# Four graph layers on eight cores: unsplit first products, attention vectors off TensorE, norms in halves on VectorE

**Profile.** One profiled execution on the slowest core, in us unless ns is written; L12 is line 12 of the kernel. 1 busy time (PEld: TensorE's weight loads), 2 busy tenths in 40 slices (PEclk: granted clock), 3 DMA queues, 4 the chain that ended last, 5 costly groups with the idle time before them and its releaser, 6 DMA issues.

```text
span 92.0 us, 1590 instructions; the slowest of 8 cores (91.0 to 92.0 us)
## 1 busy us (share of the span) xinstructions
PE 77.0 (84%) x530; PEld 70.9 (77%) x530; DVE 69.7 (76%) x169; ACT 64.8 (70%) x168; POOL 43.1 (47%) x56
## 2 busy tenths in 40 slices
PE   4991699999996989995999956999999999998100
PEld 4980599999995979875899955989998988996000
DVE  1153699999999799999999996323956388799970
ACT  6333528999999999899997664398968640766150
POOL 3000569559895932845637455005007944352350
PEclk9999858999999999999999999999999999999995
DMA  0989999992000000000000000000000000002306
GB/s 8 270 186 305 316 298 322 330 345 79 4 0 4 0 0 7 0 0 0 4 0 0 0 7 0 0 0 0 0 0 0 7 0 0 4 4 110 114 15 216
DMA packets 3753, 6.80 MB, mean 74 GB/s; under 512 B 544, under 2 KB 800, under 8 KB 3744
## 3 DMA queue, kind: packets, MB, share of 16 engines
q1 hardware_dynamic: 3744, 6.69, 23.1%
HBM read 5.64 MB, written 1.05 MB: 73 GB/s over the span
## 4 chain that ended last, share of the span: by engine, by line
PE 34%; DVE 28%; ACT 15%; DMA 7%; POOL 5%; issue 5%; SPq 1%; POOLq 1%; ACTq 0%
PE bank L252 30%; DMA xT_in<-xT_dram 7%; DVE stats L972 6%; ACT X L657 5%; DVE nod_lo L1028 4%; ACT nod_hi L557 2%; DVE X L1051 2%; ACT shift L673 2%; DVE X L1023 2%; PE bank L430 2%; ACT E L586 2%; DVE bank L1046 2%; POOL rstd L814 2%; DVE fea_lo L1018 1%; POOL WB_lo L840 1%
## 5 line engine op out<-in xcount | busy, mean ns | idle before, releaser
L814 POOL TENSOR_TENSOR rstd<-powin,minus_half 128x2 f32<-128x2 f32 x15 | 11.2, 745 | 17.3 <-DVE powin L976 17.1
L657 ACT ACTIVATE X<-X,shift,rstd 128x256 f32<-128x256 f32 x20 | 10.9, 594 | 0.3
L972 DVE BATCH_NORM_STATS2 stats<-X 128x6 f32<-128x512 f32 x14 | 9.9, 710 | 0.3
L557 ACT ACTIVATE fea_hi<-bank 128x512 fp32r<-128x512 f32 x12 | 6.9, 586 | 4.0 <-PE bank L370 3.8
L252 PE MATMUL bank<-W_hi,fea_hi 128*128 128x256 f32 x32 | 6.6, 288 | 1.0 <-ACT fea_hi L557 0.9
L673 ACT ACTIVATE shift<-minus_mean,rstd 128x1 f32<-128x1 f32 x22 | 5.2, 285 | 3.1 <-POOL rstd L814 3.0
L252 PE MATMUL bank<-adj_hi,nod_lo 128*128 128x256 f32 x32 | 6.9, 297 | 0.6 <-DVE nod_lo L1014 0.3
L252 PE MATMUL bank<-adj_hi,nod_hi 128*128 128x256 f32 x32 | 6.7, 292 | 0.8 <-ACT nod_hi L557 0.8
L252 PE MATMUL bank<-WB_hi,fea_hi 128*128 128x512 f32 x16 | 5.3, 412 | 1.7 <-POOL WB_lo L840 1.7
L1076 DVE TENSOR_TENSOR P<-bank,p_add 128x516 f32<-128x516 f32 x4 | 2.8, 695 | 5.2 <-PE bank L252 4.9
L252 PE MATMUL bank<-W_hi,fea_lo 128*128 128x256 f32 x32 | 6.6, 288 | 0.0
(11 more groups left out here) (146 smaller groups left out, 258.6 us busy)
## 6 DMA issues: line engine op xcount, KB each, us to landing
adj_in<-adjT_dram SPq DMA_DIRECT2D x4, 256.0 KB, 7.7
xT_in<-xT_dram SPq DMA_DIRECT2D x3, 256.0 KB, 7.8
X<-x_dram SPq DMA_DIRECT2D x3, 256.0 KB, 8.9
P<-wk_dram SPq DMA_DIRECT2D x3, 256.0 KB, 9.8
out_dram<-X SPq DMA_DIRECT2D x3, 256.0 KB, 2.0
rest_bc<-rest_dram SPq DMA_DIRECT2D x1, 512.5 KB, 10.6
head_in<-head_dram SPq DMA_DIRECT2D x2, 256.0 KB, 3.1
P<-w_dram SPq DMA_DIRECT2D x2, 256.0 KB, 8.5
```

The source lines that it names most:

```text
L557: return nc.scalar.activation(dst, src, ACT.Copy)
L657: last = nc.scalar.activation(nodes(target)[:, t, :], nodes(X[l][g])[:, t, :], ACT.Identity, scale=rstd[l][g][:, t:t + 1], bias=shift[l][g ...
L814: tt(rstd[l][g][:, :], powin[l][g][:, :], minus_half[:, 0:2], ALU.pow).then_inc(rstd_ready[l], 1)
L972: nc.vector.bn_stats(stats[l][g][:, :], by_turns(X[l][g])).then_inc(st_ready[l], 1)
```

**Starting point.**

| what | before |
|---|---|
| time, median of 3 runs (lowest to highest) | 95.77 us (93.75 to 95.87) |
| the profiled execution: its time | 93.77 us |
| the profiled execution: span on its slowest core | 92.0 us |
| spans of the 8 cores | 91.0 to 92.0 us |
| TensorE matmul busy | 77.0 us (84%) |
| VectorE busy | 69.7 us (76%) |
| ScalarE busy | 64.8 us (70%) |
| GpSimd busy | 43.1 us (47%) |
| chain that ended last: PE, DVE, ACT, DMA | 34%, 28%, 15%, 7% |

**Task.**

```python
# 32 graphs, each 256 nodes x 256 features (x) and 256 x 256 (adj), float32
def L0(x, a, W, b):
    return (a @ (x @ W + b)) / a.sum(-1, keepdims=True)
def L1(x, a, W):
    mask = (x != 0).any(-1, keepdims=True)
    return relu((a @ x) @ W) * mask
def L2(x, a, W, b):
    Ah = a + eye(256)
    dh = rsqrt(Ah.sum(-1))
    return relu((dh[:, None] * Ah * dh[None, :]) @ x @ W + b)
def L3(x, a, Wv, bv, aw, ab, Wk, bk):
    Xw = x @ Wv + bv
    e = leaky_relu((Xw @ aw[:256])[None, :] + (Xw @ aw[256:])[:, None] + ab, 0.2)
    al = a * exp(e)
    T = al / (al.sum(-1, keepdims=True) + 1e-12)
    return relu(x @ Wk[0] + T @ x @ Wk[1] + T @ T @ x @ Wk[2] + bk.sum(0))
for L in (L0, L1, L2, L3):
    x = layernorm(x + L(x, adj, ...))      # over the features, eps 1e-5
```

**Change tried.** The first product of every graph (x W of layer 0) and the second (adj h) of graphs 0 and 1 take their float32 operands whole, straight from the loaded tiles and one copy of h; their splits go away. The vectors Wv aw of the attention are made by multiplications on GpSimd and sums on ScalarE in place of matmuls. All normalizations but that of graph 2 in layer 3 move to VectorE, half by half, and what follows them (high parts, transposes) waits for halves. The mask of layer 1 is taken from layer 0's variance instead of a sum of absolute values on ScalarE. The loads are reordered, w2 ahead of the other weights, and the attention vectors are loaded broadcast to all partitions (384 KB). The lists of all engines are in other orders.

```diff
-BRIDGE = 5
+WHOLE_1 = (0, 1, 2, 3)
+WHOLE_2 = (0, 1)
+WHOLE_A = (3,)
+NORM_ACT = [(), (), (), (2,)]
...
             load_head(1)
             load_adj(0)
+            load_x(0)
             load_xT(1)
-            load_x(0)
+            load_x(1)
+            load_xT(2)
             load_adj(1)
-            load_xT(2)
             load_adj(2)
-            load_x(1)
+            load_x(2)
+            load_x(3)
             load_xT(3)
             load_adj(3)
-            load_x(2)
-            load_x(3)
+            load_weight(1, P0[2], w2)
+            load_wv()
+            load_att()
             load_weight(0, P0[1], w1)
-            sp.dma_start(wvT_in[:, :], wvT).then_inc(wvT_loaded, DMA)
-            sp.dma_start(awbv_sb[:, :, :], awbv).then_inc(awbv_loaded, DMA)
-            load_weight(1, P0[2], w2)
             load_weight(2, P0[3], wk[0])
+            load_weight(4, P1[2], wk[2])
+            load_rest()
             load_weight(3, P1[1], wk[1])
...
-            def first_s1_hi(t):
-                pe.wait_ge(w0_hi_ready, t + 1)
-                pe.wait_ge(first_xT_hi_ready, t + 1)
-                lhs = cols((xT_hi, xT_lo), 0)
+            def first_s1(t):
+                pe.wait_ge(head_loaded[t], DMA)
                 for i in range(2):
-                    mm(first_h[:, i, :], lhs(0, t, i), W0[0][:, t, :], start=t == 0, stop=False)
-
-            def first_s1_lo(t):
-                pe.wait_ge(w0_ready, t + 1)
-                pe.wait_ge(first_xT_ready, t + 1)
-                lhs = cols((xT_hi, xT_lo), 0)
-                for left, right in ((0, 1), (1, 0)):
-                    for i in range(2):
-                        last = mm(first_h[:, i, :], lhs(left, t, i), W0[right][:, t, :], start=False, stop=t == 1 and left == 1)
+                    last = mm(first_h[:, i, :], head_in[:, t, i * P:(i + 1) * P], w0_half(t), start=t == 0, stop=t == 1)
                 if t == 1:
                     last.then_inc(s1_done, 1)
 
             def s1(g):
-                if g == 1:
+                if g == LAST:
+                    if 0 in WHOLE_2:
+                        pe.wait_ge(h_whole_ready, 1)
+                    else:
+                        pe.wait_ge(h_ready, 1)
+                if g in WHOLE_1:
+                    pe.wait_ge(xT_loaded[g - 1], DMA)
+                    for t in range(2):
+                        pe.wait_ge(head_loaded[t], DMA)
+                    for i, o in half_of(g, 0, 0) + half_of(g, 0, 1):
+                        for t in range(2):
+                            last = mm(o, xT_in[g - 1][:, t * N + i * P:t * N + (i + 1) * P], w0_half(t), start=t == 0, stop=t == 1)
+                else:
                     pe.wait_ge(w0_ready, 2)
-                if g == LAST:
-                    pe.wait_ge(h_ready, 1)
-                pe.wait_ge(xT_ready[g - 1], 1)
-                for i in range(2):
-                    last = terms(LEFT_HIGH + LEFT_LOW, half_of(g, 0, i), cols((xT_hi, xT_lo), g),
-                                 weights(W0), starts=True, ends=True)
+                    pe.wait_ge(xT_ready[g], 1)
+                    for i in range(2):
+                        last = terms(LEFT_HIGH + LEFT_LOW, half_of(g, 0, i), cols((xT_hi, xT_lo), g),
+                                     weights(W0), starts=True, ends=True)
                 last.then_inc(s1_done, 1)
 
+            def s2(g):
+                pe.wait_ge(adj_loaded[g], DMA)
+                pe.wait_ge(ones_ready, 4)
+                pe.wait_ge(h_whole_ready, turn(WHOLE_2, g))
+                for i, o in one(g, 1) + one(g, 0):
+                    for t in range(2):
+                        last = mm(o, adj_in[g][:, t * N + i * P:t * N + (i + 1) * P], mixed(h_whole[g])[:, t, :], start=t == 0, stop=t == 1)
+                last.then_inc(s2_done, 1)
...
-            def attention_vectors():
-                pe.wait_ge(wvT_loaded, DMA)
-                pe.wait_ge(awbv_loaded, DMA)
-                pe.wait_ge(y_ready[0], 1)
-                for f in range(2):
-                    for t in range(2):
-                        mm(bank[0][:, 1, 2 * f:2 * f + 2], wvT_in[:, t * F + f * P:t * F + (f + 1) * P], awbv_sb[:, t, 0:2],
-                           start=t == 0, stop=t == 1)
-                for t in range(2):
-                    last = mm(bank[0][:, 1, 4:6], awbv_sb[:, t, 2:3].to_broadcast([P, P]), awbv_sb[:, t, 0:2], start=t == 0, stop=t == 1)
-                last.then_inc(u_done, 1)
-
             warm_up()
-            first_s1_hi(0)
-            first_s1_hi(1)
-            first_s1_lo(0)
-            first_s1_lo(1)
-            bridge()
-            s2_hi(0)
-            s2_lo(0)
+            first_s1(0)
+            first_s1(1)
+            bridge(8)
+            s2(0)
             s1(1)
             s1(2)
-            s2_hi(1)
+            s2(1)
+            s3_hi(0)
+            s2_hi(2)
+            s2_lo(2)
             s1(3)
-            s2_lo(1)
-            s2_hi(2)
-            s3_hi(0)
-            s2_lo(2)
+            s3_lo(0)
             s2_hi(3)
-            s3_lo(0)
-            attention_vectors()
+            s3_hi(1)
             s2_lo(3)
+            s3_lo(1)
             s4_hi(0)
-            s3_hi(1)
             s4_lo(0)
-            s3_lo(1)
+            s4_hi(1)
+            s4_lo(1)
             s3_hi(2)
-            s4_hi(1)
             s3_lo(2)
-            s4_lo(1)
+            s4_hi(2)
+            s5_hi(0)
+            s4_lo(2)
+            s5_lo(0)
...
+            def h_copy(g):
+                act.wait_ge(s1_done, g + 1)
+                copy(mixed(h_whole[g])[:, :, 0:F], h_of(g)).then_inc(h_whole_ready, 1)
+
+            def x1_hi(g, t):
+                wait_x(act, 0, g, t + 1)
+                copy(nodes(nod_hi[g])[:, t, :], nodes(X1[g])[:, t, :]).then_inc(x1_hi_ready, 1)
...
+            def u_sums(c):
+                act.wait_ge(u_product_ready, c + 1)
                 for t in range(2):
-                    last = nc.scalar.activation(shift[l][g][:, t:t + 1], minus_mean[l][g][:, t:t + 1], ACT.Copy, scale=scale[:, t:t + 1])
-                last.then_inc(shift_ready[l], 1)
+                    half = nodes(u_product[c])[:, t, :]
+                    last = nc.scalar.activation(half, half, ACT.Copy, accum_out=u_sb[:, 2 * t + c:2 * t + c + 1])
+                last.then_inc(u_ready, 1)
+
+            def bv_sum():
+                act.wait_ge(bv_product_ready, 2)
+                nc.scalar.activation(bv_scratch[:, :], bv_scratch[:, :], ACT.Copy, accum_out=bv_dot[:, :]).then_inc(bv_dot_ready, 1)
...
             copy(act_warm[:, 0:1], warm[:, 0:1].bitcast(FP))
-            first_xT_hi(0)
-            w0_hi(0)
-            first_xT_hi(1)
-            w0_hi(1)
+            h_copy(0)
             adj_hi_part(0)
-            xT_hi_part(1)
-            h_hi_part(0)
+            h_copy(1)
             adj_hi_part(1)
-            xT_hi_part(2)
-            xT_hi_part(3)
-            h_hi_part(1)
-            negative(0, 0)
+            x1_hi(0, 0)
+            x1_hi(0, 1)
             adj_hi_part(2)
             h_hi_part(2)
-            mean_scale(0, 0)
             adj_hi_part(3)
-            norm(0, 0)
-            x1_hi(0)
             h_hi_part(3)
+            x1_hi(1, 0)
+            x1_hi(1, 1)
             weight_hi(0)
+            t1_hi(0)
             weight_hi(1)
-            abs_sum(0)
-            negative(0, 1)
             weight_hi(2)
-            mean_scale(0, 1)
-            norm(0, 1)
-            t1_hi(0)
-            x1_hi(1)
+            x1_hi(2, 0)
+            t1_hi(1)
+            x1_hi(2, 1)
...
+            def u_products(c):
+                pool.wait_ge(wv_loaded, DMA)
+                pool.wait_ge(att_loaded, DMA)
+                tt(nodes(u_product[c]), nodes(wv_in), aw_bc[:, c * F:(c + 1) * F].unsqueeze(1).to_broadcast([P, 2, F]),
+                   ALU.mult).then_inc(u_product_ready, 1)
+
+            def bv_products():
+                pool.wait_ge(att_loaded, DMA)
+                tt(bv_scratch[:, :], aw_bc[:, 0:F], aw_bc[:, F:2 * F], ALU.add).then_inc(bv_product_ready, 1)
+                pool.wait_ge(bv_product_ready, 1)
+                tt(bv_scratch[:, :], bv_scratch[:, :], bv_bc, ALU.mult).then_inc(bv_product_ready, 1)
...
+            def norm(l, g, t):
+                if l == 1:
+                    dve.wait_ge(rstdm_ready[g], 1)
+                else:
+                    dve.wait_ge(rstd_ready[l], g + 1)
                 target = X3[g] if l == 3 else X[l + 1][g]
-                for t in range(2):
-                    last = ts(nodes(target)[:, t, :], nodes(X[l][g])[:, t, :], stats[l][g][:, 3 * t + 1:3 * t + 2], rstd[l][g][:, t:t + 1],
-                              ALU.subtract, ALU.mult)
...
-            first_xT_lo(0)
-            w0_lo(0)
-            first_xT_lo(1)
-            w0_lo(1)
-            diag_sum(0)
+                if g in h_whole:
+                    last = nc.vector.memset(mixed(h_whole[g])[:, :, F:FA], 1.0)
```

(276 more changed lines are left out.)

435 lines of the change are left out of this document (170 added, 265 removed).

**Outcome.** The kernel now needs 7.9% more time.

The changed kernel took 101.16 us (median of 4 runs, 101.0 to 101.52), the kernel before, in the 4 runs beside it, 94.81 us. Two of these 4 (95.77 and 95.87 us) were slow executions, and the ratio goes by the two fast ones (93.75 and 93.85 us): 1.0789, 95% interval 1.0735 to 1.0843, which is 7.9% slower, or 7.4 us on 93.8. The profiled execution has a span of 99.2 us on its slowest core, against 92.0.

The account below looks back on a forecast made before the run. Bounds: TensorE's waits until 10 us; VectorE, ScalarE, TensorE nearly full 16 to 56; TensorE alone to 80. Start 2, idling 1.5, tail 0.3, less 0.8 for loads: 3.0 us off 93.77, forecast 91.0 us, range 88.8 to 94.0.

Parts of the forecast that it names:

- The start: Graph 0's second product on TensorE starts near 7.5 us instead of 9.88 us, taking 2 us off the time.
- TensorE's idling from 16 to 56 us: Of the 4.09 us that TensorE idles in this middle stretch, 1.5 us goes away.
- the chain of one norm: A norm takes 0.8 us in place of 0.57 + 1.19, shortening each layer's hand-over by about 1 us.
- The norms' size: 24 halves of the first three norms move to VectorE at 414 ns each, 9.9 us in all.
- the rival: VectorE, 95% busy, gains net 3 to 5 us between 16 and 56 us; TensorE starves; about 97 us; slower: 0.10.
- Price of the unsplit products: On TensorE four unsplit products take 1.56 us against 1.42 split; six such sets add 0.8 us, about cancelled elsewhere.
- Relief of ScalarE: Norms (594 ns a half) and their shifts (285 ns) leave ScalarE, but for one graph.

**Why the prediction was wrong.**

A gain of 3 us, to 91.0 us, was forecast; the change lost 7.4 us. The main cause is that VectorE, already busy for 38.1 of the 40 us from 16 to 56, became the engine that sets the pace: it is busy for 38.8 of these 40 us and, unlike before, for 21.5 of the next 24, and TensorE idles. Two stalls, both shown by experiment, make up most of the loss. VectorE's instructions are stretched when they run beside GpSimd's: with six full-width GpSimd operations left out the kernel got back 4.2 us. And TensorE's clock falls to 1.2 GHz near 20 us, after TensorE has run dry: 16 matmuls put into that gap, which compute nothing, gave back 3.0 us. Both together took the kernel from 7.9% to 1.2% above the kernel before. The two are linked: the low part that TensorE waited for in that gap was itself late by up to 2.2 us, an estimate from two VectorE instructions of 1.77 and 1.75 us that ran beside GpSimd and take 0.68 us undisturbed.

The step that failed is the idling of TensorE between 16 and 56 us: it was to shrink by 1.5 us from 4.09, and the work that VectorE gained stood in the sum at nothing. It grew to 9.48 us, and VectorE's busy time by 10.9 us.

- **The start (forecast: 2 us gained).** The second product of graph 0 began at 8.27 us, not 9.88: 1.6 us, as the 7.5 us that had been taken for it was not reached. What failed is taking that lead as the end's. Unsplit products need no copies, so TensorE ran through them and then stood 2.40 us before graph 2's second product, whose split adjacency matrix was late in VectorE's list, behind graph 0's norm and remainder. Seven of eight cores fell to half clock; the one that did not was 95.5 us long, the others 98.3 to 99.2. With the unsplit products alone, in the old lists and with the old loads, the cores with a mean clock of 0.99 came to 91.5 to 92.5 us, level with before. One of them started 1.2 us earlier than before and idled 1.9 us more from 16 to 56 us, beside a VectorE as full as before.
- **TensorE's idling from 16 to 56 us (forecast: 1.5 us less than 4.09).** This is the step named above. The forecast followed the chain of one norm, which did become shorter (two halves in 0.73 us on VectorE, undisturbed, where ScalarE took 0.57 + 1.19), and not the queue in front of VectorE.
- **The norms' size (forecast: 24 halves at 414 ns, 9.9 us).** There are 28 halves, as four of layer 3 moved too, and they were busy for 8.3 + 4.9 + 1.1 = 14.3 us, 511 ns each. The 414 ns came from the kernel's last two norms, with little running beside them, and it is right for an undisturbed norm: the median of the largest group is 404 ns. The longest took 1335. Masks and remainders were stretched as well, up to 1.25 us for a mask of two elements a partition. VectorE's busy time rose by 10.9 us; the rival had counted 3 to 5 us net, and the sum none.
- **Price of the unsplit products (forecast: 0.14 us more a set of four).** Right in size. A set of first products took 1.54 us at full clock, and a set of second ones 1.55 (13.86 to 15.41 us), against 1.42 split. The first two sets took 3.73 us together, mostly because their weight loads waited 0.28 and 0.30 us for x to arrive, and the last took 2.82 us because the clock was halved.
- **Relief of ScalarE.** As read: its busy time fell from 64.8 to 40.1 us. It had been full beside VectorE, and here relieving one of two full engines at the cost of the other bought nothing.
- **The rival that was named,** VectorE at 95% getting more work and TensorE starving behind its remainders, with 97 us, was the mechanism; the chance of a slower kernel, 0.10, was too small, and the stretching beside GpSimd and the clock were missing from it.

What stays open: what the norms cost by themselves. Back on ScalarE in the changed lists they made it 105.85 us, and moved to VectorE in the old lists 111.95 us; in both the in-order lists stalled, so neither isolates them. The last 1.1 us was not traced, and no run took away the two GpSimd additions that made the low part late.

**What to carry to other kernels.**

When an engine is over 90% busy where the path runs, price a move onto it by what else will touch memory beside it, and not by an undisturbed row of that instruction alone; VectorE instructions between SBUF tiles must be read with GpSimd's timeline next to them. When a change makes TensorE's early work independent of copies, look for the place where it then runs dry: the stop can cost more than its length if half clock follows, and a few idle matmuls there can be cheaper. Whether it does has to be measured: a fall near 20 us cost 3.0 us here, one near 35 us cost nothing that shows. An order of instructions is part of each variant: an edit put into lists laid out for another division of work measures the lists.

**What was not expected of the hardware.**

- The clock after a short stop. In the changed kernel 1.64 us of idling on one core left it at 1.00, and 1.8 to 2.6 us on the other seven came with a fall to 1.2 GHz, which showed up to 1.2 us after work had resumed. But length alone does not decide: in the kernel before one core stood 2.21 us and kept 1.00, and with the filler matmuls all eight cores stood 1.8 us near 35 us and four of them fell. With both edits together, the filler and GpSimd relieved, two cores stood 1.93 us (first row) and 1.89 us (the others), and only the second fell: two matmuls go start to start in 0.42 to 0.44 us, where 0.24 is full clock.

```profile
32.91 0.50 PE L288 MATMUL bank<-W_hi,fea_hi 128*128 128x256 f32 x2 [1.93 <-ACT fea_hi L589]
```

```profile
33.51 0.50 PE L288 MATMUL bank<-W_hi,fea_hi 128*128 128x256 f32 x2 [1.89 <-ACT fea_hi L589]
...
34.70 0.63 PE L288 MATMUL bank<-adj_lo,nod_hi 128*128 128x256 f32 x2
35.14 0.63 PE L288 MATMUL bank<-W_hi,fea_lo 128*128 128x256 f32 x2
35.56 0.63 PE L288 MATMUL bank<-W_hi,fea_hi 128*128 128x256 f32 x2
```

The Trainium skill, page "TensorE: Matmul & The Clock Gate", section "Part 1: The HAM clock gate", says that activity decides between two rates, 1.2 and 2.4 GHz; the two paces, 0.43 and 0.24 us for two matmuls of 256 columns, are close to that ratio.
- The same VectorE instruction between SBUF tiles took 0.68 us, or 1.75 to 1.77 us beside a full-width GpSimd operation, and an instruction on two elements a partition took 0.15 or 1.25 us. In a mean over a group this shows only as a middling number.
